# A two-layer attention block after a cross attention on eight cores: projections by single group, the second layer's w1 in SBUF of its own, the output projection in one PSUM bank

**Profiler page.** The page is one execution under the profiler, slowest core; times in us unless marked ns, Lnnn a source line. Parts: engine busy times, 40 slices in busy tenths (PEclk is TensorE's granted clock), DMA queues, the critical chain, the costliest instruction groups (busy, mean ns, idle before and its releaser), DMA issues. The chain is left out here.

```text
span 159.2 us, 2816 instructions; the slowest of 8 cores (155.0 to 159.2 us)
## 1 busy us (share of the span) xinstructions
PE 137.0 (86%) x950; PEld 99.1 (62%) x950; DVE 84.5 (53%) x258; ACT 83.3 (52%) x298; POOL 65.5 (41%) x62
## 2 busy tenths in 40 slices
PE   7469988799998996688998999999654989989993
PEld 2157763444454984455885998498432668959981
DVE  0412269771355299887427242329989773371501
ACT  1102436555911696697754567268753786441530
POOL 3203005999942189500002784847993000110600
PEclk9956999999999999978999999999996599999998
DMA  4799999600000247100000046010000000000001
GB/s 117 209 310 326 312 335 343 231 2 4 2 2 16 54 135 199 62 0 0 4 0 0 2 145 212 27 49 4 4 0 0 0 2 0 4 0 0 4 0 66
DMA packets 5992, 12.66 MB, mean 80 GB/s; under 512 B 606, under 2 KB 2138, under 8 KB 5978
## 3 DMA queue, kind: packets, MB, share of 16 engines
q1 hardware_dynamic: 5402, 11.75, 23.5%
q10 hardware_dynamic: 576, 0.73, 1.6%
HBM read 11.69 MB, written 0.26 MB: 75 GB/s over the span
## 5 line engine op out<-in xcount | busy, mean ns | idle before, releaser
L499 PE MATMUL ps<-warmer 128*128 128x512 bf16 x74 | 21.5, 408 | 1.2 <-DVE warmer L947 1.2
L880 POOL TENSOR_TENSOR rstd<-veps,mhalf 128x1 f32<-128x1 f32 x8 | 4.5, 571 | 43.8 <-DVE veps L958 40.8
L904 POOL TENSOR_TENSOR wqkv_lo<-wqkv_landed,wqkv_hi 128x1024 fp32r<-128x1024 f32 x6 | 14.2, 2380 | 15.1 <-ACT wqkv_hi L778 15.0
L923 POOL TENSOR_TENSOR rnorm<-ssq,mhalf 128x8 f32<-128x8 f32 x8 | 14.7, 1849 | 8.4 <-DVE ssq L1056 8.1
L824 ACT ACTIVATE xprobs<-xprobs,nm 128x128 f32<-128x128 f32 (+1 forms) x32 | 14.3, 450 | 6.8 <-DVE nm L1072 6.8
L806 ACT ACTIVATE sq<-ps 128x64 f32<-128x64 f32 x64 | 13.3, 292 | 5.1 <-PE ps L613 4.1
L907 POOL TENSOR_TENSOR w_lo<-w_landed,w_hi 128x768 fp32r<-128x768 f32 (+1 forms) x8 | 13.5, 1707 | 3.0 <-ACT w_hi L778 2.8
L657 PE MATMUL ps<-early,xprobs 128*128 128x128 f32 x48 | 9.7, 337 | 5.7 <-DVE xprobs L1082 5.7
L806 ACT ACTIVATION_READ_ACCUMULATOR sq<-ps 128x1 f32 x64 | 13.2, 279 | 0.0
L1072 DVE CUSTOM_DVE_ANT_0 xprobs<-ps,late,rnorm 128x128 f32<-128x128 f32 (+1 forms) x32 | 11.9, 412 | 2.1 <-issue 1.1
L1082 DVE TENSOR_TENSOR xprobs<-xprobs,part 128x128 f32<-128x128 f32 (+1 forms) x32 | 12.5, 432 | 0.6
(11 more groups left out here) (123 smaller groups left out, 310.9 us busy)
## 6 DMA issues: line engine op xcount, KB each, us to landing
wqkv_landed<-in_wqkv SPq DMA_DIRECT2D x6, 512.0 KB, 8.3
w_landed<-in_w SPq DMA_DIRECT2D x2, 768.0 KB, 11.5
w<-in_w SPq DMA_DIRECT2D x2, 768.0 KB, 18.7
w_landed<-in_w SPq DMA_DIRECT2D x2, 640.0 KB, 11.9
wo<-in_wo SPq DMA_DIRECT2D x2, 512.0 KB, 19.1
late<-in_late SPq DMA_DIRECT2D x1, 976.0 KB, 15.3
wkq<-in_wk SPq DMA_DIRECT2D x1, 512.0 KB, 7.8
wkq<-in_wq SPq DMA_DIRECT2D x1, 512.0 KB, 10.3
```

The source lines that it names most:

```text
L499: pe.matmul(bank.psum[WARM][:, :], warmer[:, 0:P], warmer[:, :], start=True, stop=True)
L904: pool.tensor_tensor(lo, raw, hi.bitcast(F32), ALU.subtract).then_inc(done["low_w"].sem, 1)
L923: pool.tensor_tensor(rnorm[:, c, hf].rearrange("p t h -> p (t h)"), ssq[:, c, hf], mhalf[:, :], ALU.pow).then_inc(done["power"].sem, 1)
```

**Timings so far.**

- time, median of 3 runs: 160.96 us (160.54 to 161.37)
- the profiled execution's own time: 161.06 us
- its span, slowest of 8 cores: 159.2 us (155.0 to 159.2)
- mean granted TensorE clock of that core: 0.943
- TensorE matmuls busy: 137.0 us (86%), of which 21.5 us warm
- VectorE busy: 84.5 us (53%)
- ScalarE busy: 83.3 us (52%)
- GpSimd busy: 65.5 us (41%)
- moved by DMA: 12.66 MB

**Reference program.**

```python
def reference(x, ctx, ...):                      # x, ctx: (8, 256, 256), float32
    x = x + cross_attention(layernorm(x), ctx)   # 16 heads of 16, wq, wk, wv with biases
    t = layernorm(x)
    for l in range(2):
        h = shift_token(t)                       # second half of the features one token later
        q, k, v = split(h @ wqkv[l])             # 8 heads of 64
        q = q / clip(norm(q), 1e-12) * q_scale[l]
        k = k / clip(norm(k), 1e-12) * k_scale[l]
        o = local_attention(*rotary_xpos(q, k), v)   # window 128, looking one window back
        t = t + o @ wo[l]
        h = layernorm_affine(shift_token(t), ln_g[l], ln_b[l])
        a, g = split(h @ w1[l] + b1[l])          # 682 each
        t = t + (a * gelu(g)) @ w2[l] + b2[l]
    return x + t
```

**Change tried.**

- Keys and queries of the cross attention are projected, copied and split by single group (g, four units each) instead of by two (u), each in a bank of its own; the row maxima wait for the high part of the keys alone; all stages of the cross attention share one ring of seven banks.
- wv and bv are loaded by SyncE's queue behind wq, and the loads behind them wait until wk has landed.
- The w1 of layer 1 gets SBUF of its own, laid over the buffers of the cross attention; it is loaded once these have been read, and split by ScalarE and GpSimd beside layer 0's MLP.
- The residual and the four output products accumulate both token tiles in bank 7, with one signal at the end; the residual stands ahead of the first local scores, and each output product ahead of or between the products that mix the values.
- The floor under the sums of squares is taken by GpSimd just ahead of its power, no longer by VectorE, and GpSimd's order of the four powers is another.
- The spread of the maxima is a tensor_tensor instead of a copy; the shares are a tensor_scalar instead of a tensor_tensor.

```diff
--- before.py
+++ after.py
@@ -157,55 +157,58 @@
 
 CROSS = {
     "PE": [
-        ("warm", 0, 12), ("keys", 0), ("keys", 1), ("warm", 1, 2), ("turn_x",), ("warm", 2, 2), ("queries", 0), ("queries", 1), ("max_scores", 0),
-        ("xvalues",), ("max_scores", 1), ("warm", 3, 3), ("max_scores", 2), ("warm", 4, 3), ("turn_max", 0), ("warm", 5, 4), ("scores", 0, 0), ("scores", 0, 1),
-        ("max_scores", 3), ("warm", 6, 2), ("scores", 1, 0), ("scores", 1, 1), ("warm", 7, 3), ("turn_max", 1), ("weigh_values", 0), ("warm", 8, 3),
-        ("scores", 2, 0), ("scores", 2, 1), ("weigh_values", 1), ("warm", 9, 2), ("scores", 3, 0), ("scores", 3, 1), ("turn_out", 0),
+        ("warm", 0, 13), ("keys", 0), ("keys", 1), ("turn_x",), ("keys", 2), ("keys", 3), ("queries", 0), ("queries", 1), ("max_scores", 0),
+        ("queries", 2), ("queries", 3), ("max_scores", 1), ("xvalues",), ("max_scores", 2), ("warm", 3, 5), ("turn_max", 0), ("warm", 5, 3),
+        ("scores", 0, 0), ("scores", 0, 1), ("max_scores", 3), ("scores", 1, 0), ("scores", 1, 1), ("warm", 6, 3), ("weigh_values", 0),
+        ("turn_max", 1), ("warm", 8, 2), ("scores", 2, 0), ("scores", 2, 1), ("weigh_values", 1), ("scores", 3, 0), ("scores", 3, 1), ("turn_out", 0),
         ("weigh_values", 2), ("warm", 10, 2), ("weigh_values", 3), ("warm", 11, 4), ("turn_out", 1), ("warm", 12, 14)],
     "ACT": [
-        ("high_k", 0), ("copy_x",), ("high_k", 1), ("sel",), ("high_q", 0), ("high_q", 1), ("copy_va",), ("high_w", 0, "k"), ("high_w", 0, "q"),
-        ("low_max", 0), ("high_w", 0, "v"), ("cross_exp", 0), ("cross_exp", 1), ("cross_exp", 2), ("cross_exp", 3), ("cross_exp", 4), ("cross_exp", 5),
-        ("cross_exp", 6), ("cross_exp", 7), ("low_max", 1), ("cross_exp", 8), ("cross_exp", 9), ("cross_exp", 10), ("copy_out", 0), ("cross_exp", 11),
-        ("cross_exp", 12), ("cross_exp", 13), ("cross_exp", 14), ("cross_exp", 15), ("copy_out", 1)],
+        ("high_k", 0), ("high_k", 1), ("copy_x",), ("high_k", 2), ("high_k", 3), ("high_q", 0), ("high_q", 1), ("sel",), ("high_q", 2), ("high_q", 3),
+        ("high_w", 0, "k"), ("copy_va",), ("high_w", 0, "q"), ("low_max", 0), ("high_w", 0, "v"), ("cross_exp", 0), ("cross_exp", 1),
+        ("cross_exp", 2), ("cross_exp", 3), ("cross_exp", 4), ("cross_exp", 5), ("cross_exp", 6), ("cross_exp", 7), ("low_max", 1), ("cross_exp", 8),
+        ("cross_exp", 9), ("cross_exp", 10), ("copy_out", 0), ("cross_exp", 11), ("cross_exp", 12), ("cross_exp", 13), ("cross_exp", 14),
+        ("cross_exp", 15), ("copy_out", 1)],
     "DVE": [
-        ("stats_x", 0), ("stats_x", 1), ("norm_x", 0), ("norm_x", 1), ("low_k", 0), ("low_k", 1), ("low_q", 0), ("low_q", 1), ("take", 0), ("take", 1),
-        ("take", 2), ("take", 3), ("take", 4), ("take", 5), ("take", 6), ("take", 7), ("spread", 0), ("take", 8), ("take", 9), ("row_max", 0), ("take", 10),
-        ("take", 11), ("take", 12), ("take", 13), ("take", 14), ("take", 15), ("spread", 1), ("row_max", 1), ("attend", 0), ("part_y", 0),
+        ("stats_x", 0), ("stats_x", 1), ("norm_x", 0), ("norm_x", 1), ("low_k", 0), ("low_k", 1), ("low_k", 2), ("low_k", 3), ("low_q", 0),
+        ("low_q", 1), ("take", 0), ("take", 1), ("low_q", 2), ("take", 2), ("take", 3), ("low_q", 3), ("take", 4), ("take", 5), ("take", 6),
+        ("take", 7), ("spread", 0), ("take", 8), ("take", 9), ("row_max", 0), ("take", 10), ("take", 11), ("take", 12), ("take", 13), ("take", 14),
+        ("take", 15), ("spread", 1), ("row_max", 1), ("attend", 0), ("part_y", 0),
         ("attend", 1), ("part_y", 1), ("stats_y", 0), ("stats_y", 1), ("norm_y", 0), ("norm_y", 1)],
     "POOL": [
         ("root_x", 0), ("root_x", 1), ("bias_x",), ("low_w", 0, "k"), ("low_w", 0, "q"), ("tables",), ("low_w", 0, "v"), ("high_w1", 0, "w1a"), ("low_w", 0, "w1a"),
         ("high_w1", 0, "w1b"), ("low_w", 0, "w1b"), ("root_y", 0), ("root_y", 1)],
     "SP": [
-        ("load_w", 0, "wqkv"), ("load_late",), ("load_w", 0, "w1a"), ("load_w", 0, "w1b"), ("load_w", 0, "wo"), ("load_w", 0, "w2"), ("load_w", 1, "wo"), ("load_w", 1, "w2")],
+        ("load_w", 0, "wqkv"), ("load_late",), ("load_w", 0, "w1a"), ("load_w", 0, "w1b"), ("load_w", 0, "wo"), ("load_w", 0, "w2"), ("load_w", 1, "wo"), ("load_w", 1, "w2"), ("load_w", 1, "w1a"), ("load_w", 1, "w1b")],
 }
 LAYER = {
     "PE": [
         ("turn_y", 0), ("turn_y", 1), ("warm", 0, 2), ("project", K, 0), ("project", Q, 0), ("project", K, 1), ("project", Q, 1), ("project_v", 0),
-        ("turn_qk", K, 0), ("project_v", 1), ("turn_qk", Q, 0), ("warm", 1, 1), ("local", 0), ("turn_qk", K, 1), ("local", 1), ("turn_qk", Q, 1),
-        ("turn_probs", 0), ("turn_probs", 1), ("local", 2), ("mix", 0), ("turn_probs", 2), ("turn_probs", 3), ("local", 3), ("mix", 1), ("turn_probs", 4),
-        ("turn_probs", 5), ("residual",), ("out_shifted", 0), ("mix", 2), ("turn_probs", 6), ("turn_probs", 7), ("out_shifted", 1), ("mix", 3),
-        ("out_shifted", 2), ("out_shifted", 3), ("out_plain",), ("warm", 2, 2), ("turn_h", 0), ("turn_h", 1), ("warm", 4, 2), ("hidden", 0), ("hidden", 2), ("hidden", 1), ("hidden", 3), ("hidden", 4), ("hidden", 5), ("down", 0), ("down", 1),
-        ("down", 3), ("down", 2), ("down", 4), ("down", 5), ("warm", 3, 2)],
+        ("turn_qk", K, 0), ("project_v", 1), ("turn_qk", Q, 0), ("residual",), ("local", 0), ("turn_qk", K, 1), ("local", 1), ("turn_qk", Q, 1),
+        ("turn_probs", 0), ("turn_probs", 1), ("local", 2), ("mix", 0), ("turn_probs", 2), ("turn_probs", 3), ("local", 3), ("mix", 1),
+        ("out_shifted", 0), ("turn_probs", 4), ("turn_probs", 5), ("out_shifted", 1), ("mix", 2), ("turn_probs", 6), ("turn_probs", 7),
+        ("out_shifted", 2), ("mix", 3), ("out_shifted", 3), ("out_plain",), ("warm", 2, 2), ("turn_h", 0), ("turn_h", 1), ("warm", 4, 2), ("hidden", 0),
+        ("hidden", 2), ("hidden", 1), ("hidden", 3), ("hidden", 4), ("hidden", 5), ("down", 0), ("down", 1), ("down", 3), ("down", 2), ("down", 4),
+        ("down", 5), ("warm", 3, 2)],
     "ACT": [
         ("high_y",), ("square", K, 0), ("square", Q, 0), ("square", K, 1), ("square", Q, 1), ("copy_v", 0), ("copy_qk", K, 0), ("copy_qk", Q, 0),
         ("copy_v", 1), ("local_exp", 0), ("local_exp", 1), ("copy_qk", K, 1), ("copy_probs", 0), ("copy_qk", Q, 1), ("local_exp", 2), ("copy_probs", 1),
         ("local_exp", 3), ("local_exp", 4), ("copy_o", 0), ("copy_probs", 2), ("copy_probs", 3), ("local_exp", 5),
         ("local_exp", 6), ("copy_o", 1), ("copy_probs", 4), ("copy_probs", 5), ("local_exp", 7), ("copy_o", 2), ("copy_probs", 6), ("copy_probs", 7),
-        ("copy_o", 3), ("gelu_table",), ("keep_y", 0), ("keep_y", 1), ("high_z", 0), ("high_z", 1), ("NEXT", "high_w", "k"), ("gelu", 0),
-        ("NEXT", "high_w", "v"), ("gelu", 1), ("NEXT", "high_w", "q"), ("gelu", 2), ("gelu", 3), ("gelu", 4), ("gelu", 5), ("exp_table",),
-        ("NEXT", "high_w", "w1a")],
+        ("copy_o", 3), ("gelu_table",), ("high_z", 0), ("high_z", 1), ("keep_y", 0), ("keep_y", 1), ("NEXT", "high_w", "k"), ("gelu", 0),
+        ("NEXT", "high_w", "v"), ("gelu", 1), ("NEXT", "high_w", "q"), ("gelu", 2), ("NEXT", "high_w", "w1a"), ("gelu", 3), ("gelu", 4), ("gelu", 5),
+        ("exp_table",), ("NEXT", "high_w", "w1b")],
     "DVE": [
-        ("low_y",), ("ssq", K, 0), ("rotate", K, 0), ("add_k", 0), ("rotate", Q, 0), ("ssq", K, 1), ("ssq", Q, 0), ("add_q", 0), ("rotate", K, 1),
-        ("add_k", 1), ("rotate", Q, 1), ("add_q", 1), ("ssq", Q, 1), ("local_max", 0), ("local_max", 1), ("share", 0), ("local_max", 2), ("share", 1),
+        ("low_y",), ("rotate", K, 0), ("add_k", 0), ("rotate", Q, 0), ("add_q", 0), ("rotate", K, 1),
+        ("add_k", 1), ("rotate", Q, 1), ("add_q", 1), ("local_max", 0), ("local_max", 1), ("share", 0), ("local_max", 2), ("share", 1),
         ("local_max", 3), ("share", 2), ("local_max", 4), ("share", 3), ("local_max", 5), ("share", 4), ("local_max", 6), ("share", 5), ("local_max", 7),
         ("share", 6), ("share", 7), ("stats_h", 0), ("stats_h", 1), ("norm_h", 0), ("norm_h", 1), ("scale_z", 1),
         ("scale_z", 0), ("low_z", 0), ("low_z", 1), ("gate", 0), ("gate", 1), ("add_y",), ("gate", 3), ("gate", 2), ("gate", 4), ("gate", 5),
         ("add_down", 0), ("add_down", 1)],
     "POOL": [
-        ("power", K, 0), ("scale_k", 0), ("power", K, 1), ("power", Q, 0), ("scale_k", 1), ("power", Q, 1), ("LATER", "low_w", "w1b"), ("root_h", 0), ("root_h", 1), ("NEXT", "low_w", "k"), ("NEXT", "low_w", "v"),
-        ("NEXT", "low_w", "q"), ("add_bias",), ("NEXT", "low_w", "w1a"), ("NEXT", "high_w1", "w1b")],
+        ("power", K, 0), ("scale_k", 0), ("power", Q, 0), ("power", K, 1), ("scale_k", 1), ("power", Q, 1), ("root_h", 0), ("root_h", 1),
+        ("NEXT", "low_w", "k"), ("NEXT", "low_w", "v"), ("NEXT", "low_w", "q"), ("NEXT", "low_w", "w1a"), ("add_bias",), ("NEXT", "low_w", "w1b")],
     "SP": [
```

(154 more changed lines are left out.)

39 lines of the change are left out of this document (20 added, 19 removed).

**Outcome.** The edit saved 5.2% of the run time.

| | before | after |
|---|---|---|
| time, median of 4 runs | 161.17 us (160.54 to 161.56) | 154.5 us (152.44 to 161.19) |
| ratio of undisturbed runs | | 0.9475, 95% interval 0.9431 to 0.9519 |
| spans of the 8 cores, median | 157.2 us | 148.9 us |
| TensorE matmuls busy, profiled core | 137.0 us, 21.5 us of it warm | 132.7 us, 18.0 us of it warm |
| VectorE / ScalarE / GpSimd busy | 84.5 / 83.3 / 65.5 us | 81.2 / 84.6 / 65.0 us |

The ratio makes it about 152.7 us: 8.5 us faster.

What follows compares the result with a forecast made beforehand. No engine bounds the whole; where the change acts first, the cross attention waits for one chain. 161.0 - 5.5 (cross attention) - 1.2 (floor) + 0.3 (bias) = 154.6 us, range 151.0 to 157.8.

Steps and rivals of the forecast that it cites:

- The cross attention: Front of the kernel: earlier keys, x turned amid them, single groups and more full clock save 5.5 us, nearly all reaching its end.
- The keys' earlier start: Cross attention: with wv and bv loaded behind wk, the keys start 1 us earlier than 9.16 us.
- The step that failed: Cross attention: the 5.5 us reach its end nearly whole, since maxima, exponentials and GpSimd's splitting start earlier by as much.
- The floor: Each layer, before the first masked maximum: VectorE loses the floor's 1.01 us, GpSimd takes it up; 0.6 us a layer, 1.2 us.
- The bias behind the split: Layer boundary: GpSimd splits layer 1's w1a (3.59 us) ahead of the bias, which slightly overruns its need at 101.10; 0.3 us lost.
- The output projection: In a single bank it comes out even: one product fewer behind the last mix, but no early signal for the first tile.
- The strongest way to slower: TensorE waits for shifted rows and the overrun bias stalls the layer boundary, 4 us each: 162.5 us; slower given 0.05.
- the shifted rows: Residual ahead of the local scores: TensorE waits for these rows, queued behind layer 1's w1; 4 us, part of the slower case.

**Why the prediction was right, and what it had wrong.**

The forecast was 154.6 us in a range of 151.0 to 157.8; the kernel takes about 152.7 us. The direction and the range held, but the sum was made of the wrong parts: the cross attention was overrated by 3.0 to 3.6 us, and the largest gain, 3.7 us, was missing. The two nearly cancel, and that the total came so near is luck.

**The main cause, missed.** The largest part of the gain is in layer 1's attention: from the first masked maximum to the first statistics it takes 17.84 us and not 21.54, 3.7 of 8.4 us. There, in the kernel before, GpSimd's low split of w1b (raw weight less its high part, 3.07 us) ran against VectorE's first share (a head's probabilities times one over their sum), which took 3.10 us in place of 0.63; TensorE stood 2.96 us, and its granted clock was half (1.2 of 2.4 GHz) for 6.8 us on six cores and 3.4 us on two. Having a room of its own for layer 1's w1 lets the split run beside layer 0's MLP. With that part alone on the kernel before, the stretch fell to 17.71 us and the kernel by 2.8 us; with only the split put back into the kernel after, the share took 2.53 us, the stretch 20.60 us and the kernel about 155.0 us, 2.3 us more. On the one core that kept its clock the held share cost 1.6 us; half clock costs the others 1.2 to 2.4 us more. This agrees with the Trainium skill, SBUF — State Buffer, "Who interferes with whom": a VectorE instruction with two SBUF inputs, or in a 2-port mode as tensor_scalar can be, contends with a GpSimd instruction that reads SBUF, and the second to be issued waits for the whole of the first. One pair ran otherwise here, and there the measurement decides: beside GpSimd's power (a tensor_tensor of 128x8 from SBUF, 1.67 us) VectorE's add of two SBUF operands kept its 0.69 us and the share its 0.55. The forecast counted only what GpSimd's splits cost at the layer boundary, and never asked what taking one out of layer 1's attention frees.

**The cross attention, overrated.** The forecast had 5.5 us there, of which nearly all was to reach its end. At the first row maxima the lead is 3.1 us between the two kernels' traces, and 4.3 us against the kernel after with the old cross attention put back. The keys' earlier start, 1 us of the 5.5, did not come: 8.3 against 8.2 us in the median. The step that failed is that the lead reaches the end: y is normalised only 1.9 us earlier (2.5 us against the old cross attention in the same kernel, which takes about 154.6 us). The lead is lost between the last maximum and y, which takes 16.87 us where it took 14.84. Three things meet there. The spread of the second half's maxima (VectorE lays them out for TensorE to turn) is held to 2.19 us, 0.29 alone, by GpSimd's low split of v. TensorE's clock is half for part of this stretch on all 8 cores, and on only three of the 8 before. And TensorE's list has the weighting of the first values ahead of the turning of the maxima. On cores with a whole clock the stretch takes 14.6 to 14.8 us with the old cross attention, 16.35 and 16.37 us with the new one (one core each of two runs), and 15.46 us with the split of v moved out of the way (one core). So of the 2.0 us lost, by these few cores, about 0.9 are the hold and 0.5 the clock; 0.6 are not explained. In the medians they hide each other: moving the split of v alone changed nothing (16.82 us), turning the maxima first alone cost time (18.41 us, with half clock for 6.8 us on seven cores), and both together brought back 0.7 us.

**The floor, right in size.** The forecast had 0.6 us a layer, for the 1.01 us that VectorE's floor stood in front of the first masked maximum, less what GpSimd takes on. With the floor back on VectorE, masked maxima start 0.96 and 1.23 us later and 0.38 us a layer is given back: 0.6 and 0.85 us, 1.4 us in all against 1.2 forecast. What the forecast didn't say is that the floor itself takes 0.16 us; the rest of the 1.01 us was again a hold, behind GpSimd's scaling of the keys.

**The bias behind the split, harmless.** The forecast charged 0.3 us for GpSimd's split of w1a ahead of the bias. The bias ended at 96.53 us and the output sum began at 96.91, held by the down projection; the MLP took 21.18 us and 21.10 before. 0.1 us at most.

**The output projection, even as forecast, but for the clock.** The forecast had the single bank come out even. In layer 0 the stretch from masked maximum to statistics is 17.84 us on all cores; before, it was 17.72 us on the two cores with the clock whole and 18.58 us on the six others, which had half clock for 3.4 us. So the new order and banks gain no time where the clock is whole, and 0.7 us in the median come from a dip of the clock that no longer happens. It stayed away with the floor put back, with the cross attention put back and with the slower shares, and it was there in five of 8 cores when only w1 was changed; that leaves the new order of TensorE or ScalarE, which no run undid, so this is inferred and not shown.

**The strongest way to slower did not come.** Neither the shifted rows nor the bias held TensorE at the boundaries: the residual ran as 1.03 us without a wait ahead of the local scores.

**What to carry to other kernels.**

Before moving a long GpSimd instruction, look at which VectorE instruction it runs against, in its old place as in its new one: an instruction of VectorE several times longer than its like, ending when GpSimd's ends, is a wait that no wait list shows. On a chain that TensorE waits in, count such a hold twice, for the idle time and for the lower clock behind it. And follow a lead to the end of its stage: 3 to 4 us at the first maxima were 2 to 2.5 us at the end of the cross attention. Where the clock halves on some cores and not on others, compare a stretch on the cores that kept it: one such core showed 0.9 us that the median of eight hid.

**What the runs showed of the hardware.**

- A tensor_scalar of 128x128 and 128x256 float32 in SBUF is held by a GpSimd tensor_tensor just as the tensor_tensor form is: 2.53 us for 0.55, against 3.10 for 0.63. The hold goes instruction by instruction: with two instructions on each side, each of the share's ended just behind one of the split's.
- Not every GpSimd instruction holds. While its power of 128x8 ran (58.76 to 60.43 us), VectorE's tensor_tensor of 128x512 from two SBUF operands started at 59.88 and took 0.69 us, as everywhere. GpSimd's scaling of 128x512 (1.4 us) does hold: VectorE's floor of 128x8 took 1.00 us beside it, 0.16 alone.
- A GpSimd copy (1.5 us) holds VectorE's tensor_tensor as well: the spread took 1.29 us beside it, 0.29 alone. As a copy the spread was held too, 2.16 us beside the low split of v and the copy behind it, 0.29 to 0.75 on other cores of the same execution.
- The same 2.68 us of TensorE idle were followed by half clock on seven cores and by none on the eighth, in one execution: 20.6 to 21.8 us against 19.44 us for the same work.
